# Merged down projection, weights placed anew and a reordered drain in a one-layer language-model tower

## The chip, the cores and the metric

The kernel runs on one core of one Trainium2 chip. The metric is device time of one execution in microseconds. TensorE (PE in the profile), VectorE (DVE), ScalarE (ACT) and GpSimd (POOL) run their own instruction streams and meet through semaphores; SyncE (SP) issues the loads and stores.

## The reference

```
h = embedding(x) + lora_A[x] @ lora_B                       # 16 x 128 tokens, width 256
h = h + gated_linear_attention(layernorm(h))                # 4 heads, chunks of 64
h = h + ffn(layernorm(h))

def ffn(inputs):                                            # E = 8 experts, each owns 1/8 of the positions
    gate = einsum("becd,edf->becf", x, w1)                  # d = 256, f = 704
    up   = einsum("becd,edf->becf", x, w3)
    out  = einsum("becf,efd->becd", silu(gate) * up, w2)
```

All of it is float32.

## The kernel before

Every float32 operand of a matmul is split in a high part, which ACT makes by a copy to the matmul's rounded float32 type, and a remainder, raw minus high part, which DVE or POOL makes by a subtraction. A product is then three matmuls: high by high, low by high, high by low (`split_mm`, lines 1159 to 1161).

**Attention.** The 16 sequences go in NP = 8 pairs through a software pipeline, `step(i)`. In step i the first norm of pair i + 1 (`en`), the projections of pair i (`fw`), the values and gating of pair i - 1 (`bk`) and the output projection of pair i - 2 (`cc`) are worked on. PE opens a step by transposing the normed tokens (line 1312); that writes PSUM bank 3 and waits until DVE's `o_low` has read the bank. Each engine's order is written by hand. DVE closes a step with `gated` (line 872), `first_normed` (two TENSOR_SCALAR, line 845, SBUF to SBUF), `gated_qk`, `o_low` (line 878).

In steps 3 to 7 POOL also splits one chunk each of expert 0's weights (`split_first`, lines 462 and 466), and a sixth chunk after the last step. In steps 3 to 5 the gather of a later pair's embedding rows stands ahead of the split on POOL; in steps 6 and 7 there is nothing left to gather.

**Drain.** After the last step, with L = 7 and M = 6, the last two pairs are finished: scores and values of L, gating of M and L, output projections of M and L, second norm of M and L, transposes, and the split x2 for the experts. Head scales (`head_scales`, lines 491 and 494 on POOL) and SiLU (line 587 on ACT) feed `gated`.

**Experts.** For each of 8 experts the hidden width 704 is cut in FC = 6 chunks (five of 128, one of 64). PE alternates `up(e, c)` (12 matmuls, 6 for the last chunk) with `down(e, c - 2)`. `down` has, for each half of the tokens, three matmuls of 256 columns: hidden high by w2 high, hidden high by w2 low (lines 1463, 1464), and hidden low by w2 high (line 1466); chunk 5 packs the hidden remainder into spare rows and has two. The sums stand in 256 columns of a bank of their own (`y_ps[s][t]`). Meanwhile ACT and POOL split the next expert's w1 and w3, ACT and DVE its w2. DVE's `result` (line 1111), in chunk 2 of the next expert, adds the residual to both halves. Expert 7's halves are finished singly.

Of the kernel before, what the change touches and what calls it, by code (L numbers as in the profile page):

```python
# [21 lines left out]
NV = H * DV  # L22
# [19 lines left out]
PAD = 16  # L42
# [25 lines left out]
def layer_kernel(nc, ids, table, w_attn, w_o, low_rank, g_norm, w13, w2,  # L68
# [5 lines left out]
    with ctx:  # L74
# [8 lines left out]

        ident = sb("ident", [P, P])
# [21 lines left out]
        wa_hi = sb("wa_hi", [P, KT, WCOLS - RANK], f32r)  # L106
        wa_lo = sb("wa_lo", [P, KT, WCOLS - RANK], f32r)
# [14 lines left out]
        ids_f = sb("ids_f", [P, B])  # L122
# [79 lines left out]
        y_done = sem("y_done")  # L202
# [69 lines left out]

        def chunk13(c):
            return (c * C13, C13 if c < FC - 1 else T13)
# [4 lines left out]
        def split2(c):  # L279

            return slice(W13 + PAD + c * D, W13 + PAD + (c + 1) * D) if isinstance(c, int) else bass.ds(c * D + (W13 + PAD), D)
# [143 lines left out]
        def _(pool):  # L425
# [32 lines left out]
            def split_first(c):  # L458

                cols = first13(c)  # L460
                pool.wait_ge(w13_hi_done, c + 1)
                nc.gpsimd.tensor_tensor(e_lo[:, cols], raw[0][:, cols],
                                        e_hi[:, cols].bitcast(f32), ALU.subtract).then_inc(w13_lo_done, 1)
                cols, own = first2(c), split2(c)
                pool.wait_ge(w2_hi_done, c + 1)
                nc.gpsimd.tensor_tensor(e_lo[:, own], raw[0][:, cols], e_hi[:, own].bitcast(f32),
                                        ALU.subtract).then_inc(w2_lo_done, 1)
# [36 lines left out]
            def step(i):  # L504
# [8 lines left out]
                if first_chunk(i - 1):  # L513
                    split_first(i - 3)
# [11 lines left out]
            split_first(FC - 1)  # L526
            for t in range(2):
                head_scales(NP - 1, t)
            wait_apart(pool, mv2_done, NP - 1, pool_passed)
# [18 lines left out]
        def _(act):  # L548
# [52 lines left out]
            def split_high(i):  # L601
                c = i - 2
                act.wait_ge(raw13a_in[0], 16)
                act.wait_ge(raw13b_in[0], 16)
                act.wait_ge(raw2_in[0], 16)
                copy(e_hi[:, first13(c)], raw[0][:, first13(c)]).then_inc(w13_hi_done, 1)
                cols, own = first2(c), split2(c)
                copy(e_hi[:, own], raw[0][:, cols]).then_inc(w2_hi_done, 1)
# [44 lines left out]
            def step(i):  # L653
# [18 lines left out]
                if opened(fw):  # L672
                    act.wait_ge(wa_v_in, 16)
                    copy(wa_hi[:, :, WQKG - RANK:], wa_raw[:, :, WQKG:]).then_inc(wa_hi_done, 1)
                    act.wait_ge(wa_g_in, 16)
                    copy(wa_hi[:, :, WQK - RANK:WQKG - RANK], wa_raw[:, :, WQK:WQKG]).then_inc(wa_hi_done, 1)
# [11 lines left out]
                if late(fw):  # L688
                    decays(fw)
                    square(bk, 1)  # L690
                    v_copy(fw, 0)
                    second_normed(cc)
                    v_copy(fw, 1)
                    x2_high(cc)
                    table_set(TABLE_SILU)
                    split_high(i)
# [25 lines left out]
            square(L, 0)  # L722
            square(L, 1)
# [34 lines left out]
            def w2_high(e, s, c):  # L758
# [4 lines left out]
                copy(e_hi[:, split2(c)], raw[1 - s][:, a:a + n]).then_inc(w2_hi_done, 1)  # L763
# [28 lines left out]
        def _(dve):  # L792
# [23 lines left out]
            def wa_low(part, cols):  # L816
                dve.wait_ge(wa_hi_done, part)
                own = slice(cols.start - RANK, cols.stop - RANK)
# [110 lines left out]
            def second_norm(j):  # L929
                need(dve, mv2_done, j)  # L930
                wait_apart(dve, h2_done, j + 1, dve_passed)
                norm_stats(h2, 0, stats2, bn2_done)
                need(dve, shift2_done, j)
# [43 lines left out]
            wa_low(1, slice(RANK, WQK))  # L977
# [26 lines left out]
            def step(i):  # L1004
# [14 lines left out]
                if opened(fw):  # L1019
                    wa_low(2, slice(WQKG, WCOLS))  # L1020
                    wa_low(3, slice(WQK, WQKG))
# [8 lines left out]
                if on(cc):  # L1030
                    second_residual(cc)
                    second_norm(cc)
# [41 lines left out]
            o_low(L, 0)  # L1074
            o_low(L, 1)
            second_residual(M)
            second_norm(M)
# [74 lines left out]
        def _(pe):  # L1152
# [10 lines left out]

            COL_Q, COL_K, COL_G, COL_V = 0, D, 2 * D, 2 * D + NV
# [245 lines left out]
            scores(L)  # L1410
            xt2(M - 1)
            o_transpose(M, 0)
# [38 lines left out]
            def down(e, s, c, halves=(0, 1)):  # L1451
                n = e * FC + c
                a = split2(c).start
                pe.wait_ge(hlo_done, n + 1)
                pe.wait_ge(w2_lo_done, n + 1)
                if c == 0:
                    need(pe, y_done, e - 1)
                for t in halves:
                    w = slot(c) + t * P
                    h, y = slice(w, w + P), y_ps[s][t][:, 0:D]  # L1460
# [83 lines left out]
```

## Time and profile before

| | us |
|---|---|
| median of 3 runs (lowest, highest) | 263.26 (263.23, 263.36) |
| the profiled execution | 263.36 |
| its span | 261.6 |
| PE / DVE / ACT / POOL busy in the span | 244.4 / 193.0 / 187.0 / 123.5 |
| attention and drain, up to the experts' first matmul | 165.8 |
| experts | 95.8 |

1.8 us of the profiled execution lie outside the span. Durations of single matmuls overlap, since PE is pipelined: what one costs is the distance from its start to the next one's. The TensorE clock is granted in full in every slice.

### The profile page before, as it was taken

Reading aid. Unit: us, or ns where it says so; the run is one execution under the profiler, and the core shown is the slowest. Engines: PE = TensorE matmul, PEld = TensorE weight load, DVE = VectorE, ACT = ScalarE, POOL = GpSimd, SP = SyncE. Lnnn points to the kernel's source line nnn. Section 1 sums busy time; section 2 is a strip of 40 time slices with the busy share of each in tenths; the row PEclk is TensorE's granted clock in tenths of the full one; section 3 lists DMA queues with packets and bytes.
Section 4 is the critical chain, followed back from the end, with each engine's and each line's share of the span. In section 5 each row is a group of like instructions: output and inputs, shape, how many; then the busy total and the mean of one; then the engine's idle time right before and its main releaser. Section 6 shows DMA issues by size and latency. Waiting matters only on the chain. (4 is left out here: it accounts for less than half of the span.)

```text
span 261.6 us, 5914 instructions
## 1 busy us (share of the span) xinstructions
PE 244.4 (93%) x1912; PEld 227.0 (87%) x1912; DVE 193.0 (74%) x446; ACT 187.0 (71%) x388; POOL 123.5 (47%) x150
## 2 busy tenths in 40 slices
PE   5699997999999999989989988999999999999994
PEld 5586886988989989879879777899999999999994
DVE  5648898897887978978977786566676667677653
ACT  2466877697796885956956864888787788778741
POOL 3424335174480761803804340276666767676500
PEclk9999999999999999999999999999999999999999
DMA  4697265103120121001001001694849595650211
GB/s 124 96 330 284 45 244 142 41 4 43 43 36 8 43 43 40 2 0 43 0 0 43 0 1 44 213 353 120 295 141 335 178 322 183 239 203 0 84 40 40
DMA packets 11673, 29.06 MB, mean 111 GB/s; under 512 B 1408, under 2 KB 6272, under 8 KB 11648
## 3 DMA queue, kind: packets, MB, share of 16 engines
q1 hardware_dynamic: 10880, 26.51, 29.4%
q0 software_dynamic: 768, 2.23, 5.1%
q8 instruction: 15, 0.25, 0.4%
q14 instruction: 10, 0.08, 0.1%
HBM read 24.54 MB, written 4.19 MB: 110 GB/s over the span
## 5 line engine op out<-in xcount | busy, mean ns | idle before, releaser
L539 POOL TENSOR_TENSOR e_lo<-raw,e_hi 128x512 fp32r<-128x512 f32 (+1 forms) x42 | 54.8, 1312 | 29.8 <-ACT e_hi L550 29.6
L1159 PE MATMUL bank<-x_hi,e_hi 128*128 128x256 f32 x176 | 48.7, 277 | 0.1
L1161 PE MATMUL bank<-x_hi,e_lo 128*128 128x256 f32 x176 | 48.6, 276 | 0.0
L1160 PE MATMUL bank<-x_lo,e_hi 128*128 128x256 f32 x176 | 48.6, 276 | 0.0
L550 ACT ACTIVATE e_hi<-raw 128x512 fp32r<-128x512 f32 (+2 forms) x96 | 47.2, 498 | 0.0
L1123 DVE TENSOR_TENSOR bank<-am,bank 128x256 f32<-128x256 f32 (+1 forms) x48 | 20.6, 429 | 24.9 <-ACT am L772 23.1
L550 ACT ACTIVATE o_hi<-bank 128x256 fp32r<-128x256 f32 (+1 forms) x64 | 28.0, 437 | 7.7 <-DVE bank L1123 4.5
L1159 PEld LDWEIGHTS bank<-x_hi,e_hi 128*128 128x128 f32 x176 | 33.0, 188 | 0.3 <-DVE x_lo L1095 0.3
L1161 PEld LDWEIGHTS bank<-x_hi,e_lo 128*128 128x128 f32 x176 | 33.0, 188 | 0.0
L1160 PEld LDWEIGHTS bank<-x_lo,e_hi 128*128 128x128 f32 x176 | 33.0, 188 | 0.0
L772 ACT ACTIVATE am<-bank 128x256 f32<-128x256 f32 (+1 forms) x48 | 18.3, 382 | 17.2 <-PE bank L1161 16.7
L1463 PE MATMUL bank<-e_hi,o_hi 128*128 128x256 f32 x96 | 26.6, 281 | 0.7 <-DVE o_hi L1131 0.7
L1159 PE MATMUL bank<-wa_hi,x_hi 128*128 128x512 f32 x64 | 26.6, 416 | 0.6 <-DVE wa_lo L819 0.4
L1464 PE MATMUL bank<-e_lo,o_hi 128*128 128x256 f32 x96 | 26.5, 280 | 0.0
L1161 PE MATMUL bank<-wa_hi,x_lo 128*128 128x512 f32 x64 | 25.2, 394 | 0.0
L1160 PE MATMUL bank<-wa_lo,x_hi 128*128 128x512 f32 x64 | 25.1, 393 | 0.0
L553 ACT ACT_TABLE_LOAD x18 | 23.1, 1283 | 1.1 <-PEq L1534 0.8
L450 POOL DMA_INDIRECT Hres<-table,ids_ok x16 | 16.8, 1047 | 14.2 <-DMA raw<-w_attn 7.7
L1466 PE MATMUL bank<-e_hi,o_lo 128*128 128x256 f32 x80 | 22.4, 280 | 0.0
L481 POOL TENSOR_SCALAR veps<-mv 128x2 f32<-128x2 f32 x6 | 1.2, 193 | 44.8 <-DVE mv L840 44.8
L1131 DVE TENSOR_TENSOR o_lo<-bank,o_hi 128x256 fp32r<-128x256 f32 x40 | 17.0, 425 | 5.7 <-ACT o_hi L550 2.3
L872 DVE SCALAR_TENSOR_TENSOR og<-bank,rr,sg 128x128 f32<-128x128 f32 x64 | 18.0, 344 | 2.0 <-POOL rr L494 1.9
(131 smaller groups left out, 690.1 us busy)
## 6 DMA issues: line engine op xcount, KB each, us to landing
raw<-w SPq DMA_DIRECT2D x16, 768.0 KB, 5.6
raw<-w SPq DMA_DIRECT2D x8, 640.0 KB, 4.6
sg<-scratch SPq DMA_DIRECT2D x8, 256.0 KB, 4.6
scratch<-h SPq DMA_DIRECT2D x14, 128.0 KB
out<-v_sb SPq DMA_DIRECT2D x7, 256.0 KB, 4.1
raw<-w_attn SPq DMA_DIRECT2D x2, 512.0 KB, 6.2
raw<-w_attn SPq DMA_DIRECT2D x1, 528.0 KB, 4.8
raw<-w_o SPq DMA_DIRECT2D x1, 512.0 KB, 3.9
```

The source lines that it names most:

```text
L539: nc.gpsimd.tensor_tensor(e_lo[:, a:a + n], raw[1 - s][:, a:a + n], e_hi[:, a:a + n].bitcast(f32), ALU.subtract).then_inc(w13_lo_done, 1)
L550: return nc.scalar.activation(dst, src, ACT.Copy)
L553: act.add_instruction(mybir.InstLoadActFuncSet(name=nc.get_next_instruction_name(), engine=mybir.EngineType.Activation, act_func_set_id=n))
L772: nc.scalar.activation(s_act[0:r, w:w + ET], gu_ps[c % 3][0:r, 0:ET], ACT.Silu).then_inc(act_done, 1)
L872: last = nc.vector.scalar_tensor_tensor(og[:, t, cols], o_bank(j, t)[:, cols], rr[:, t, h:h + 1], sg[:, t, cols], ALU.mult, ALU.mult)
L1123: nc.vector.tensor_tensor(product(c), s_act[0:r, w:w + ET], up, ALU.mult).then_inc(mul_done, 1)
L1159: mm(out, wh, xh, start=k == 0, stop=False)
L1160: mm(out, wh, xl, start=False, stop=False)
L1161: last = mm(out, wl, xh, start=False, stop=k == n - 1)
L1463: mm(y, h_hi[:, h], e_hi[:, a:a + D], start=c == 0, stop=False)
L1464: last = mm(y, h_hi[:, h], e_lo[:, a:a + D], start=False, stop=c == FC - 1)
L1466: last = mm(y, h_lo[:, h], e_hi[:, a:a + D], start=False, stop=False)
```

## The change

Seven edits, in three groups.

1. *Down projection.* w2's high part and remainder stand side by side in one tile, `e_w2[:, c, 0:2, :]`. For experts 0 to 6, hidden high times both is one matmul of 512 columns: the sum of the remainders lands in columns 256 to 511 of the same bank. `result` has two more DVE adds for it.
2. *Placement.* Gaps of 32 columns stand between K and G and at the end of `wa_hi` and `wa_lo`; `e_hi` has a gap of 48, `e_lo` none, `ids_f` moves between tiles. No instruction is added by it.
3. *Order.* POOL's `split_first` waits for `xn_done`, that is for DVE's `first_normed` of the step before; the sixth split goes behind the last two head scales. On ACT in the last step the SiLU table load goes ahead of the second norm, and the last high split from ahead of `o_high(M, 0)` to behind `square(L, 0)`. On DVE `second_residual(M)` goes ahead of `o_low(L, 1)`, and `close_h2(0)` between the statistics and the aggregate of M. On PE `o_transpose(M, 0)` goes ahead of `xt2(M - 1)`.

```diff
@@ buffers
-        e_hi = sb("e_hi", [P, RAW + 2 * PAD], f32r)
-        e_lo = sb("e_lo", [P, RAW + 2 * PAD], f32r)
+        e_hi = sb("e_hi", [P, W13 + 48], f32r)
+        e_w2 = sb("e_w2", [P, FC, 2, D], f32r)
+        ids_f = sb("ids_f", [P, B])
+        e_lo = sb("e_lo", [P, W13], f32r)
-        wa_hi = sb("wa_hi", [P, KT, WCOLS - RANK], f32r)
+        wa_hi = sb("wa_hi", [P, KT, WCOLS - RANK + 2 * PADW], f32r)
...
+        COL_Q, COL_K, COL_G, COL_V = 0, D, 2 * D + PADW, 2 * D + PADW + NV
@@ POOL, step(i) and after the steps
                 if first_chunk(i - 1):
+                    pool.wait_ge(xn_done, i + 1)
                     split_first(i - 3)
...
+            for t in range(2):
+                head_scales(NP - 1, t)
             split_first(FC - 1)
-            for t in range(2):
-                head_scales(NP - 1, t)
@@ DVE, result
-                    last = nc.vector.tensor_tensor(y_out[:, s, t * D:(t + 1) * D], y_ps[s][t][:, 0:D],
-                                                   h_res[:, s, t * D:(t + 1) * D], ALU.add)
+                    nc.vector.tensor_tensor(y_out[:, s, t * D:(t + 1) * D], y_ps[s][t][:, 0:D],
+                                            h_res[:, s, t * D:(t + 1) * D], ALU.add).then_inc(y_high_done, 1)
+                for t in range(2):
+                    dve.wait_ge(y_high_done, 2 * e + t + 1)
+                    last = nc.vector.tensor_tensor(y_out[:, s, t * D:(t + 1) * D], y_out[:, s, t * D:(t + 1) * D],
+                                                   y_ps[s][t][:, D:2 * D], ALU.add)
                 last.then_inc(y_done, 1)
@@ PE, down
-                    mm(y, h_hi[:, h], e_hi[:, a:a + D], start=c == 0, stop=False)
-                    last = mm(y, h_hi[:, h], e_lo[:, a:a + D], start=False, stop=c == FC - 1)
-                    if c < FC - 1:
-                        last = mm(y, h_lo[:, h], e_hi[:, a:a + D], start=False, stop=False)
+                    if e < E - 1:
+                        last = mm(y[:, 0:2 * D], h_hi[:, h], e_w2[:, c, :, :].rearrange("p w d -> p (w d)"),
+                                  start=first, stop=final)
+                    else:
+
+                        mm(y[:, 0:D], h_hi[:, h], e_w2[:, c, 0, :], start=first, stop=False)
+                        last = mm(y[:, 0:D], h_hi[:, h], e_w2[:, c, 1, :], start=False, stop=final)
+                    if not final:
+                        last = mm(y[:, 0:D], h_lo[:, h], e_w2[:, c, 0, :], start=False, stop=False)
```

How the rows stand, by three places. Names are those of the tiles: o_hi and o_lo hold the hidden part in the experts (`h_hi`, `h_lo`), x2 the tokens, and bank3 and bank4 are an expert's sums.

PE in the experts, one `down` of expert 0 with the last matmul of an `up` before it. Before:

```order
L1161 MATMUL bank1<-x2_hi,e_lo 128x256
L1463 MATMUL bank3<-e_hi,o_hi 128x256
L1464 MATMUL bank3<-e_lo,o_hi 128x256
L1466 MATMUL bank3<-e_hi,o_lo 128x256
L1463 MATMUL bank4<-e_hi,o_hi 128x256
L1464 MATMUL bank4<-e_lo,o_hi 128x256
L1466 MATMUL bank4<-e_hi,o_lo 128x256
```

The same place in the change:

```order
L1175 MATMUL bank1<-x2_hi,e_lo 128x256
L1476 MATMUL bank3<-e_w2,o_hi 128x512
L1483 MATMUL bank3<-e_w2,o_lo 128x256
L1476 MATMUL bank4<-e_w2,o_hi 128x512
L1483 MATMUL bank4<-e_w2,o_lo 128x256
```

Six matmuls of 256 columns became two of 512 and two of 256; the columns streamed are as many.

ACT from the last values copy of the last step into the drain (sq is `square`, xn `second_normed`, sg SiLU, o_hi `o_high`, x_hi `x2_high`). Before:

```order
L597 ACTIVATE xn<-h,shift,rstd 128x256 x2
L550 ACTIVATE v_sb<-bank 128x512
L550 ACTIVATE x_hi<-bank 128x2x8x32
L553 ACT_TABLE_LOAD
L550 ACTIVATE e_hi<-raw 128x256 x2
L550 ACTIVATE o_hi<-bank 128x512
L569 ACTIVATE sq<-bank 128x512 x2
L587 ACTIVATE sg<-bank 128x512
```

In the change:

```order
L560 ACT_TABLE_LOAD
L604 ACTIVATE xn<-h,shift,rstd 128x256 x2
L557 ACTIVATE v_sb<-bank 128x512
L557 ACTIVATE x_hi<-bank 128x2x8x32
L557 ACTIVATE o_hi<-bank 128x512
L576 ACTIVATE sq<-bank 128x512
L557 ACTIVATE e_hi<-raw 128x256
L557 ACTIVATE e_w<-raw 128x256
L576 ACTIVATE sq<-bank 128x512
L594 ACTIVATE sg<-bank 128x512
```

The table load went up three instructions, and the two split copies went from ahead of both squares to between them.

DVE later in the drain (h is `second_residual(M)`, Hres `close_h2`). Before:

```order
L872 SCALAR_TENSOR_TENSOR og<-bank,rr,sg 128x128 x4
L878 TENSOR_TENSOR o_lo<-bank,o_hi 128x512 x2
L926 TENSOR_TENSOR h<-Hres,bank 128x512
L832 BN_STATS stats<-h 128x6 x2
L840 BN_AGGR mv<-stats 128x2 x2
L1081 TENSOR_TENSOR Hres<-Hres,bank 128x256
```

In the change:

```order
L878 SCALAR_TENSOR_TENSOR og<-bank,rr,sg 128x128 x4
L884 TENSOR_TENSOR o_lo<-bank,o_hi 128x512
L932 TENSOR_TENSOR h<-Hres,bank 128x512
L884 TENSOR_TENSOR o_lo<-bank,o_hi 128x512
L838 BN_STATS stats<-h 128x6 x2
L1089 TENSOR_TENSOR Hres<-Hres,bank 128x256
L846 BN_AGGR mv<-stats 128x2 x2
```

The residual went ahead of the second `o_low`, and one `close_h2` between statistics and aggregate.

## Rows read from the trace of the kernel before

**Rows 1.** Busy time of each engine by stretch of the span (columns: stretch and length, then each engine's busy us and instructions, TensorE clock, DMA)

```profile
77.37:94.81 17.44, 17.31 (x131) 15.66 (x131) 14.63 (x33) 13.80 (x25) 9.40 (x15) 1.00 0.15 32
...
94.81:113.53 18.72, 17.35 (x132) 15.54 (x131) 16.12 (x34) 14.60 (x26) 9.04 (x14) 1.00 0.11 24
...
113.53:132.30 18.77, 17.53 (x130) 15.66 (x131) 15.97 (x34) 13.94 (x24) 7.30 (x12) 1.00 0.05 15
...
165.82:254.74 88.92, 88.92 (x774) 88.92 (x775) 58.30 (x148) 67.83 (x177) 54.83 (x42) 1.00 0.57 196
```

**Rows 2.** Timeline of DVE and POOL (start us, us, engine, line, operation, count)

```profile
92.02 0.79 DVE L845 TENSOR_SCALAR xn<-Hres,mv,rstd 128x256 f32 x2
...
94.52 1.30 POOL L462 TENSOR_TENSOR e_lo<-raw,e_hi 128x512 fp32r<-128x512 f32 x1
...
95.69 0.69 DVE L878 TENSOR_TENSOR o_lo<-bank,o_hi 128x512 fp32r<-128x512 f32 x1 [1.09 <-ACT o_hi L550]
...
109.40 1.29 POOL L462 TENSOR_TENSOR e_lo<-raw,e_hi 128x512 fp32r<-128x512 f32 x1
...
109.46 2.12 DVE L845 TENSOR_SCALAR xn<-Hres,mv,rstd 128x256 f32 x2
```

**Rows 3.** Timeline of PE, the rows with a wait ahead of them

```profile
113.53 0.63 PE L1312 MATMUL bank<-ident,xn 128*128 128x128 f32 x4 [1.25 <-DVE o_lo L878]
...
147.62 2.05 PE L1219 MATMUL bank<-v_sb,am 128*128 128x128 f32 x16 [0.37 <-DVE am L855]
...
155.50 0.66 PE L1253 MATMUL bank<-ident,og 128*128 128x128 f32 x4 [0.78 <-DVE og L872]
...
163.09 0.66 PE L1202 MATMUL bank<-ident,xn 128*128 128x128 f32 x4 [0.82 <-ACT xn L597]
```

**Rows 4.** Timeline of ACT and DVE in the drain

```profile
147.47 1.28 ACT L553 ACT_TABLE_LOAD   x1
...
148.76 0.72 ACT L550 ACTIVATE e_hi<-raw 128x256 fp32r<-128x256 f32 x2
...
150.49 0.69 DVE L863 TENSOR_REDUCE ss<-sq 128x4 f32<-128x512 f32 x1 [1.28 <-ACT sq L569]
...
152.68 1.13 DVE L872 SCALAR_TENSOR_TENSOR og<-bank,rr,sg 128x128 f32<-128x128 f32 x4
...
158.26 0.69 DVE L878 TENSOR_TENSOR o_lo<-bank,o_hi 128x512 fp32r<-128x512 f32 x1 [2.09 <-ACT o_hi L550]
...
158.87 0.68 DVE L926 TENSOR_TENSOR h<-Hres,bank 128x512 f32<-128x512 f32 x1
```

**Rows 5.** Timeline of PE: first and last matmuls of unbroken series

```profile
103.89 0.28 PE L1159 MATMUL bank<-x_hi,wa_hi 128*128 128x256 f32 x1
...
105.25 0.39 PE L1159 MATMUL bank<-wa_hi,x_hi 128*128 128x512 f32 x1
...
107.77 0.39 PE L1161 MATMUL bank<-wa_hi,x_lo 128*128 128x512 f32 x1
...
124.12 0.40 PE L1159 MATMUL bank<-wa_hi,x_hi 128*128 128x512 f32 x1
...
126.69 0.40 PE L1161 MATMUL bank<-wa_hi,x_lo 128*128 128x512 f32 x1
...
220.11 0.28 PE L1463 MATMUL bank<-e_hi,o_hi 128*128 128x256 f32 x1
...
220.81 0.28 PE L1159 MATMUL bank<-x_hi,e_hi 128*128 128x256 f32 x1
```

**Rows 6.** Timeline of DVE and PE around the result of one expert

```profile
206.33 0.75 DVE L1111 TENSOR_TENSOR v_sb<-bank,sg 128x256 f32<-128x256 f32 x2
...
208.06 0.42 DVE L1131 TENSOR_TENSOR o_lo<-bank,o_hi 128x256 fp32r<-128x256 f32 x1
...
209.24 0.43 DVE L1123 TENSOR_TENSOR bank<-am,bank 128x256 f32<-128x256 f32 x1 [0.76 <-ACT am L772]
...
210.01 0.28 PE L1463 MATMUL bank<-e_hi,o_hi 128*128 128x256 f32 x1
```

More of the change, by code:

```diff
@@ L41 @@
 RAW = W13 + FC * D
-PAD = 16
+PADW = 32
 BLK = 32
@@ L201, in layer_kernel @@
         res_in = [sem(f"res_in{s}") for s in range(2)]
-        y_done = sem("y_done")
+        y_high_done, y_done = sem("y_high_done"), sem("y_done")
         stored = [sem(f"stored{s}") for s in range(2)]
@@ L277, in chunk2, with split2 @@
             return (W13 + c * D, D)
-        def split2(c):
-            return slice(W13 + PAD + c * D, W13 + PAD + (c + 1) * D) if isinstance(c, int) else bass.ds(c * D + (W13 + PAD), D)
+        def split2(c, low):
+            if isinstance(c, int):
+                return e_w2[:, c, low, :]
+            return e_w2[:, bass.ds(c, 1), low, :].rearrange("p o d -> p (o d)")
         def rows2(c):
@@ L606, in split_high @@
                 copy(e_hi[:, first13(c)], raw[0][:, first13(c)]).then_inc(w13_hi_done, 1)
-                cols, own = first2(c), split2(c)
-                copy(e_hi[:, own], raw[0][:, cols]).then_inc(w2_hi_done, 1)
+                copy(split2(c, 0), raw[0][:, first2(c)]).then_inc(w2_hi_done, 1)
             def x_high(j):
@@ L762, in w2_high @@
                 act.wait_ge(down_done, e * FC + c + 1)
-                copy(e_hi[:, split2(c)], raw[1 - s][:, a:a + n]).then_inc(w2_hi_done, 1)
+                copy(split2(c, 0), raw[1 - s][:, a:a + n]).then_inc(w2_hi_done, 1)
             def expert(e, s, before=True, after=True):
@@ L814, in _, with wa_low @@
             wo_scaled, wo_hi_done = sem("wo_scaled"), sem("wo_hi_done")
-            def wa_low(part, cols):
+            def wa_low(part, cols, at):
                 dve.wait_ge(wa_hi_done, part)
-                own = slice(cols.start - RANK, cols.stop - RANK)
+                own = slice(at, at + cols.stop - cols.start)
                 nc.vector.tensor_tensor(wa_lo[:, :, own], wa_raw[:, :, cols],
@@ L974, in one_normed @@
                                         ALU.subtract, ALU.mult).then_inc(done, 1)
-            wa_low(1, slice(RANK, WQK))
+            wa_low(1, slice(RANK, WQK), COL_Q)
             open_lr_low(0)
@@ L1019, in step @@
                 if opened(fw):
-                    wa_low(2, slice(WQKG, WCOLS))
-                    wa_low(3, slice(WQK, WQKG))
+                    wa_low(2, slice(WQKG, WCOLS), COL_V)
+                    wa_low(3, slice(WQK, WQKG), COL_G)
                     first_residual(en)
@@ L1410, in _ @@
             scores(L)
+            o_transpose(M, 0)
             xt2(M - 1)
-            o_transpose(M, 0)
             values(L, 0)
@@ L1457, in down @@
                     need(pe, y_done, e - 1)
+                first, final = c == 0, c == FC - 1
                 for t in halves:
                     w = slot(c) + t * P
[L1460 to L1466 removed]
+                    h, y = slice(w, w + P), y_ps[s][t]
+                    if e < E - 1:
[6 more added lines that the diff above has]
+                        last = mm(y[:, 0:D], h_lo[:, h], e_w2[:, c, 0, :], start=False, stop=False)
                 return last
```

33 lines of the change are left out of this document (16 added, 17 removed).

## The prediction

> **What bounds the kernel now.** I read the page first: PE is busy 93% of the span, at the full clock in every slice. Then the busy time by stretch, to see where PE is full and where it isn't. In the experts' stretch PE is busy 88.92 us of 88.92: that stage is worth exactly what its matmuls cost. A plain attention step is 17.44 us long with PE busy 17.31, also full. But the next two steps are 18.72 and 18.77 us with about the same PE work, 17.35 and 17.53 [rows 1]. So there are holes in PE's stream, and the list of waits by line and the timeline of PE place them: 1.25 us ahead of the transposes that open step 6, 0.78 ahead of `o_transpose(L, 1)` and 0.82 ahead of `xt2(M)` in the drain [rows 3]; a step after the first, PE idles 18.77 - 17.53 = 1.24 us again. The reader should see that a term of the sum is either matmul spacing or one of these holes; work of other engines counts only where it ends in one.
>
> **The two steps that are 1.3 us too long.** The hole is put down to DVE's `o_low`, but DVE is in order, so I looked at what stands ahead. In the plain step DVE's two normed instructions take 0.79 us together, and POOL's split begins 1.7 us after they are over, behind its gathers. In step 5, which closes at 109, POOL has no gather left: its split starts at 109.40, DVE's normed pair at 109.46, and the pair takes 2.12 us [rows 2]. 2.12 less 0.79 is 1.33 us, the length of the hole and of the excess of the step; the other step repeats it. The new wait on `xn_done` holds POOL's split back until the pair is done, about 0.9 us. Queued behind the split on POOL are `second_rstd` and `head_scales`, whose inputs come with the next step; the ones who wait for the split are PE's first expert and SP's refill, over 30 us away. Next in line on DVE after the pair are `gated_qk` and `o_low`. In the plain step the second `o_low`, 0.69 us, ran beside POOL's split and was not stretched [rows 2], so the later split should do no harm there. In the other steps the wait is met before POOL reaches it. Saved: 18.72 - 17.44 + 18.77 - 17.44 = 2.6 us [rows 1]. Bounds: 2.3 (PE's idle time in the two, 1.37 and 1.24, less the plain step's 0.13 each) and 2.7 (twice 1.33).
>
> The Trainium skill (SBUF — State Buffer, Who interferes with whom) has this as a lock: a tensor_scalar in a two-port mode and a GpSimd instruction exclude each other for a whole instruction, and an instruction with at most one SBUF input outside those modes is not touched. By that rule the split moved in the drain costs DVE nothing either, since `gated` and `o_low` each read one tensor from SBUF and one from PSUM; had they been held, it would be the second rival below.
>
> **Drain, first hole (0.78 us).** PE waits for `gated(L, 1)`. Behind it stands a chain: `square(L, 0)` on ACT, its sum on DVE, the head scale on POOL, `gated(L, 0)` on DVE, `gated(L, 1)`. Before, ACT does the table load (1.28 us) and two split copies (0.72) between `x2_high` and that square, and DVE idles 1.28 us for it, until 150.49; gated follows at 152.68 [rows 4]. In the change the load is over early, and `square(L, 0)` can start as soon as its values are there, 1.2 us earlier; the sixth POOL split stands no longer ahead of the head scales. DVE has `gated(M, 1)` ahead of the sum, and that slips by 0.6 us (see below), so the sum starts not 1.3 but about 0.7 us earlier, and with the old durations both gated follow, and PE's transposes at about 154.8 instead of 155.50. What comes late instead: `second_normed(M - 1)` and with it `xt2(M - 1)`, by the load's 1.28 us. PE does `o_transpose(M, 0)` meanwhile and gets to its values at 147.62 only, where it waited for the masked scores [rows 3]: by the chain xt2 is issued just before. `x2_low`, and behind it `gated(M, 1)`, slip 0.6 us, still ahead of PE's transposes of it. Without that cover it costs up to 1.3 us. I take 0.7; bounds 0 and 0.8.
>
> **Drain, second hole (0.82 us).** DVE idles 2.09 us for ACT's o_hi copy, then does `o_low(L, 1)` and only then the residual of M [rows 4]. The residual needs the same matmul that ACT's copy waits for, so in the change it runs in the idle time, and all that follows starts 0.6 us earlier (158.26 to 158.87, one instruction's spacing). The aggregate, too, used to wait for its statistics with nothing to do; `close_h2(0)`, itself on the later chain, fills that. So the aggregate of M comes 0.8 us earlier, with it `xt2(M)`, and the chain of L over `close_h2(1)`, which stood behind both, has as much to give. The experts start 0.8 us earlier. Bounds 0.6 (the spacing alone) and 0.82 (the hole).
>
> **Merged matmuls.** Six spacings of `down` take 0.70 us (220.11 to 220.81). The nearest rows for 512 columns are the gate and value projections: 0.229 us each in one series (105.25 to 107.77, eleven) and 0.234 in another (124.12 to 126.69, eleven). Rows for 256 columns are 0.113 (103.89 to 105.25, twelve) and `down`'s own 0.70 / 6 = 0.117 [rows 5]. So one of 512 is two of 256: a full chunk becomes 2 x 0.229 to 0.234 + 2 x 0.117 = 0.69 to 0.70. Over 7 experts of 6 chunks that is 0 to 0.5 us; should the new places bring the fast level, 6 x 0.113 = 0.68, it is 1.1; at 0.236 for one of 512 it is a loss of 0.1. I take 0.35, near the level most rows show.
>
> The Trainium skill (TensorE: Matmul & The Clock Gate, Back-to-back issue gap) puts the isolated gap at N/2.4 + 2.5 ns. An estimate by that rule is 2.5 ns for each of 84 merged pairs, 0.2 us, and the sum would be 259.1. The rows are 5 to 8% slower per column than it says.
>
> **Two more adds.** `result` takes 0.75 us for two adds [rows 6]; the two new ones take as much, seven times, 5.3 us of DVE work. The wait on `y_high_done` is met, since the other half's add lies between. Queued behind it is the product of chunk 3: it and its remainder end at 208.48 + 0.75 = 209.23, and PE's `down` reads that at 210.01, after `up` of chunk 5 [rows 6]. 0.8 us stay free. One chunk later DVE has an idle wait of 0.76 us ahead of its product (209.24), which takes up the delay. The store and the residual load behind it have a whole expert. Cost: nothing, as long as the 1.53 us ahead of `down` cover it; uncovered, 0.75 for each expert.
>
> **Placement.** Nothing here shows what the address of an operand does: the same instructions with the same tiles run at 0.229 in one step and at 0.234 in the next [rows 5]. 192 matmuls of 512 columns read `wa`, and 192 of 256, for which I take the two levels 0.113 and 0.117; at half and half, all to the fast ones saves 96 x 5 + 96 x 4 ns = 0.9 us, all to the slow ones costs as much. I take 0.
>
> **Sum.** 2.6 + 0.7 + 0.8 + 0.35 = 4.45 us off the profiled execution's own 263.36 (its span and 1.8 us around it, which I leave) gives 258.9. That execution is 0.1 above the median of the runs shown; I stay at 258.9.
>
> **Rivals.**
> - *Parts of the drain don't arrive* (table load ahead of the norm uncovered, or another wait behind the gap), or the placement lands on the slow level: one of them takes 0.8 to 1.6 back, 259.7 to 260.5. For it: chains over four engines, each link of which I moved. 20%.
> - *The moved split on POOL stretches DVE in the drain*, or the stretched pair had another cause than POOL's split: the first costs 1.5 us (POOL's two instructions of about 0.75) and gives 260.4, the second leaves the 2.6, so 261.5. Against it: the pair is stretched where the starts coincide and nowhere else. 6%.
> - *The fast level everywhere*: 0.75 more in `down` and 0.9 in the projections, 257.3. For it: such a level exists [rows 5], and the merged stream is new. 10%.
> - *Slower*: the two adds end up in PE's stream. DVE's order puts them ahead of chunk 3's product; if that remainder is more than 1.53 us late at `down`, each expert pays. It decides from there; paid in full (7 x 0.75) the sum is 264.2, 0.8 us slower than before. Against it: the 0.8 us that stay free after the shift. 4%.
>
> **How the numbers follow.** The forecast, 258.0 to 259.5, has 60%. The range for 8 in 10 takes in most of the fast and of the first rival: 257.2 to 260.8. What a measurement can tell from no change is 0.2%, 0.5 us: faster 0.94, same 0.02, slower 0.04.
>
> **What the new profile would show.** Steps from 94.8 on all 17.4 to 17.5 us, the normed pair 0.8 us in each and POOL's split behind it; no wait ahead of the transposes of steps 6 and 7. PE's wait ahead of `o_transpose(L, 1)` under 0.2 us. The aggregate of M 1.5 us earlier against the start of the drain. In the experts PE busy throughout, the merged matmuls 0.229 to 0.234 us apart, `result` 1.5 us long and no wait of `down` for DVE. I am wrong if a wait for DVE appears once per expert, or if the matmul spacing moves by more than 2% either way: with PE full nearly throughout, 2% is some 4 us.

## The result, and the profile after

| kernel | median us | runs from .. to | ratio to before, 95% interval |
|---|---|---|---|
| before | 263.25 | 263.11 .. 263.36 (4) | |
| the change | 261.0 | 260.88 .. 261.09 (4) | 0.9908 [0.9896, 0.992] |

The forecast was 258.9 us, with a range of 257.2 to 260.8. The change is faster, but by 2.25 us and not by 4.4. The profiled execution took 260.94 us, its span is 259.2.

I compared by stage first. Busy time by stretch, the kernel after; the stretches are the three attention steps, the drain, and the experts up to PE's one wait for DVE in the last of them; the first three answer to [rows 1]:

```profile
77.37:94.79 17.42, 17.29 (x133) 15.56 (x131) 14.63 (x33) 13.83 (x25) 9.37 (x15) 1.00 0.15 32
94.79:112.10 17.31, 17.18 (x131) 15.49 (x131) 14.59 (x33) 13.72 (x25) 8.92 (x14) 1.00 0.11 25
112.10:129.47 17.37, 17.25 (x132) 15.55 (x131) 14.58 (x33) 13.74 (x25) 7.28 (x13) 1.00 0.06 16
...
129.47:161.84 32.37, 31.29 (x247) 27.70 (x245) 25.32 (x58) 22.09 (x42) 8.53 (x17) 1.00 0.09 26
...
161.84:254.74 92.90, 92.90 (x709) 88.85 (x709) 74.38 (x165) 68.51 (x181) 53.15 (x42) 1.00 0.54 188
```

The same last two stretches before:

```profile
132.30:165.82 33.52, 31.02 (x245) 27.71 (x245) 25.14 (x58) 21.15 (x40) 8.44 (x16) 1.00 0.09 25
...
165.82:257.15 91.33, 91.33 (x793) 91.12 (x793) 59.59 (x151) 69.05 (x181) 54.83 (x42) 1.00 0.55 191
```

The steps that took 18.72 and 18.77 us [rows 1] take 17.31 and 17.37, and the drain 32.37 where it took 33.52.
So the experts begin at 161.84 and not at 165.82, 3.98 us earlier. But up to PE's wait in the last of them they take 92.90 where they took 91.33, and PE is busy all of it, as before. **1.6 us are lost inside the experts with no wait at all.** A list of waits can't show that; the matmuls themselves must be slower. The groups of PE by line do show it. Before, in the experts (the tail of a row is count, then busy us and mean ns of one, then idle time):

```profile
L1159 PE MATMUL bank<-x_hi,e_hi 128*128 128x256 f32 x176 | 48.7, 277 | 0.1
...
L1464 PE MATMUL bank<-e_lo,o_hi 128*128 128x256 f32 x93 | 25.7, 280 | 0.0
```

and after ("e_w" is `e_w2`, "o_hi" and "o_lo" are `h_hi` and `h_lo`; the other two lines of `up`, L1174 and L1175, read the same 280):

```profile
L1173 PE MATMUL bank<-x_hi,e_hi 128*128 128x256 f32 x167 | 46.7, 280 | 0.0
L1476 PE MATMUL bank<-e_w,o_hi 128*128 128x512 f32 x84 | 30.7, 397 | 0.0
L1483 PE MATMUL bank<-e_w,o_lo 128*128 128x256 f32 x80 | 22.4, 281 | 0.0
```

The matmuls of `up` (x with the first weights) went from 276 or 277 ns to 280. The change doesn't touch them. A mean of 280 is a mixture: single ones are 276 or 281, and 276 goes with starts 0.1133 us apart, 281 with 0.1177. I call these the fast and the slow level; the granted clock is 1.00 at both. The fast one is the 0.113 of [rows 5]. The 0.117 that `down` has there is something else: its six starts are 0.118, 0.114, 0.118, 0.117, 0.121 and 0.119 us apart, unevenly, and the `up` behind it is at 0.1133. The timeline of PE after, over one `down` and the `up` behind it (only the first matmul of each three of `up` is shown):

```profile
177.74 0.39 PE L1476 MATMUL bank<-e_w,o_hi 128*128 128x512 f32 x1
177.97 0.28 PE L1483 MATMUL bank<-e_w,o_lo 128*128 128x256 f32 x1
178.09 0.40 PE L1476 MATMUL bank<-e_w,o_hi 128*128 128x512 f32 x1
178.32 0.28 PE L1483 MATMUL bank<-e_w,o_lo 128*128 128x256 f32 x1
178.44 0.28 PE L1173 MATMUL bank<-x_hi,e_hi 128*128 128x256 f32 x1
...
179.85 0.40 PE L1476 MATMUL bank<-e_w,o_hi 128*128 128x512 f32 x1
```

The first matmul of 512 columns takes 0.23 us to the next start, the second 0.235, and the two of 256 take 0.118; the chunk takes 178.44 - 177.74 = 0.70 us, as six of 256 did [rows 5]. The twelve matmuls of `up` behind it take 179.85 - 178.44 = 1.41 us, where the same twelve took 1.36 (218.04 to 218.75 is a `down`, 216.68 to 218.04 the `up` before it):

```profile
216.68 0.28 PE L1159 MATMUL bank<-x_hi,e_hi 128*128 128x256 f32 x1
...
218.04 0.28 PE L1463 MATMUL bank<-e_hi,o_hi 128*128 128x256 f32 x1
...
218.75 0.28 PE L1159 MATMUL bank<-x_hi,e_hi 128*128 128x256 f32 x1
```

After the last chunk of an expert, two matmuls of 512 and no remainder, `up` is back at 1.36 us (176.38 to 177.74):

```profile
175.91 0.63 PE L1476 MATMUL bank<-e_w,o_hi 128*128 128x512 f32 x2
176.38 0.28 PE L1173 MATMUL bank<-x_hi,e_hi 128*128 128x256 f32 x1
```

Summed over all spacings, the 528 matmuls of `up` take 61.6 us after and 60.0 before, and `down`'s chunks the same 0.70 to 0.71. That is the loss.

What I had feared of DVE is there, and hidden. `result` takes twice 0.74 us, and it pushes the remainder of the second weights (L1112) to where POOL's split has just begun:

```profile
203.02 0.74 DVE L1121 TENSOR_TENSOR v_sb<-bank,sg 128x256 f32<-128x256 f32 x2
203.68 0.74 DVE L1125 TENSOR_TENSOR v_sb<-v_sb,bank 128x256 f32<-128x256 f32 x2
204.47 1.29 POOL L546 TENSOR_TENSOR e_lo<-raw,e_hi 128x512 fp32r<-128x512 f32 x1 [0.77 <-ACT e_hi L557]
204.67 1.38 DVE L1112 TENSOR_TENSOR e_w<-raw,e_w 128x256 fp32r<-128x256 f32 x1
...
206.59 1.30 POOL L546 TENSOR_TENSOR e_lo<-raw,e_hi 128x512 fp32r<-128x512 f32 x1 [0.83 <-ACT e_hi L557]
206.63 1.54 DVE L1112 TENSOR_TENSOR e_w<-raw,e_w 128x256 fp32r<-128x256 f32 x1
```

1.38 and 1.54 us for an instruction that is 0.42 long otherwise. The Trainium skill (SBUF — State Buffer, Who interferes with whom) says that a DVE instruction with two SBUF inputs contends with a GpSimd instruction that reads SBUF; this one reads `raw` and `e_w2`, and the trace agrees. PE didn't wait for any of it.

### The profile page after: what moved, and what is told of

Same layout as the page of the kernel before. It is cut to its first block, busy times and chain, and to the rows that moved or that the text cites. A ratio compares the mean times of both kernels' runs of the same rounds, so it can differ in the third digit from the quotient of the medians.

```text
span 259.2 us, 5769 instructions
## 1 busy us (share of the span) xinstructions
PE 245.9 (95%) x1828; PEld 224.4 (87%) x1828; DVE 205.1 (79%) x460; ACT 186.2 (72%) x388; POOL 121.4 (47%) x150
## 4 chain that ended last, share of the span: by engine, by line
PE 79%; DVE 6%; ACT 4%; issue 2%; POOL 0%; DVEq 0%; POOLq 0%
PE bank L1173 17%; PE bank L1174 17%; PE bank L1175 17%; PE bank L1476 8%; PE bank L1231 5%; PE bank L1483 3%; PE bank L1290 3%; PE bank L1265 2%; PE bank L1324 1%; DVE og L878 1%; PE bank L1273 1%; ACT L560 1%; PE bank L1214 1%; PE bank L1350 1%; PE bank L1366 1%
## 5 line engine op out<-in xcount | busy, mean ns | idle before, releaser
L546 POOL TENSOR_TENSOR e_lo<-raw,e_hi 128x512 fp32r<-128x512 f32 (+1 forms) x42 | 53.2, 1266 | 32.9 <-ACT e_hi L557 32.8
L1173 PE MATMUL bank<-x_hi,e_hi 128*128 128x256 f32 x176 | 49.3, 280 | 0.1
L1174 PE MATMUL bank<-x_lo,e_hi 128*128 128x256 f32 x176 | 49.2, 280 | 0.0
L1175 PE MATMUL bank<-x_hi,e_lo 128*128 128x256 f32 x176 | 49.2, 280 | 0.0
L1174 PEld LDWEIGHTS bank<-x_lo,e_hi 128*128 128x128 f32 x176 | 33.0, 188 | 0.3
L1175 PEld LDWEIGHTS bank<-x_hi,e_lo 128*128 128x128 f32 x176 | 33.0, 188 | 0.0
L1476 PE MATMUL bank<-e_w,o_hi 128*128 128x512 f32 x84 | 30.7, 397 | 0.0
L1112 DVE TENSOR_TENSOR e_w<-raw,e_w 128x256 fp32r<-128x256 f32 x42 | 30.1, 716 | 0.2
L557 ACT ACTIVATE e_hi<-raw 128x512 fp32r<-128x512 f32 (+2 forms) x48 | 28.2, 587 | 0.0
L1175 PE MATMUL bank<-wa_hi,x_lo 128*128 128x512 f32 x64 | 25.3, 395 | 0.0
L1174 PE MATMUL bank<-wa_lo,x_hi 128*128 128x512 f32 x64 | 25.3, 395 | 0.0
L1483 PE MATMUL bank<-e_w,o_lo 128*128 128x256 f32 x80 | 22.4, 281 | 0.0
L557 ACT ACTIVATE e_w<-raw 128x256 fp32r<-128x256 f32 (+1 forms) x48 | 19.6, 409 | 0.0
```

The costliest lines, as they stand in the source:

```text
L546: nc.gpsimd.tensor_tensor(e_lo[:, a:a + n], raw[1 - s][:, a:a + n], e_hi[:, a:a + n].bitcast(f32), ALU.subtract).then_inc(w13_lo_done, 1)
L557: return nc.scalar.activation(dst, src, ACT.Copy)
L1112: nc.vector.tensor_tensor(split2(c, 1), raw[1 - s][:, a:a + n], split2(c, 0).bitcast(f32), ALU.subtract).then_inc(w2_lo_done, 1)
L1173: mm(out, wh, xh, start=k == 0, stop=False)
L1174: mm(out, wh, xl, start=False, stop=False)
L1175: last = mm(out, wl, xh, start=False, stop=k == n - 1)
```

## The experiments

Theory A: matmuls of 256 columns run at one of two spacings, and a stream carries its level along; the merged `down` (512, 256, 512, 256 columns) leaves it at the slow one. Rival B: the new places of the experts' weights are behind it. Rival C: DVE's added work is. All kernels of a group ran on one chip beside the kernel before (263.4 to 263.5).

| run | median us | runs from .. to | ratio to before, 95% interval |
|---|---|---|---|
| e1, order alone | 259.48 | 259.21 .. 260.04 | 0.9852 [0.9837, 0.9867] |
| e2, change, not merged | 258.33 | 258.23 .. 259.09 | 0.9803 [0.979, 0.9815] |
| e3, remainder first | 261.46 | 261.34 .. 262.86 | 0.9932 [0.9913, 0.9951] |
| e4, second adds left out | 260.95 | 260.88 .. 261.63 | 0.9908 [0.9894, 0.9922] |
| e5, 512, 512, 256, 256 | 259.24 | 258.74 .. 259.31 | 0.9828 [0.9812, 0.9845] |
| e6, remainder widened | 267.66 | 267.35 .. 268.7 | 1.017 [1.0149, 1.0191] |
| e7, merged in chunks 0 and 5 | 261.49 | 261.26 .. 262.07 | 0.9919 [0.9903, 0.9934] |
| e8, as e2, no gaps in `wa` | 260.04 | 258.13 .. 261.71 | 0.9847 [0.9799, 0.9896] |
| e9, as e8, chunk 0 as in e5 | 258.56 | 258.43 .. 258.87 | 0.9818 [0.9805, 0.983] |
| e10, merge and adds alone | 265.21 | 264.96 .. 266.87 | 1.0077 [1.0056, 1.0098] |
| e11, experts' weights in their new places alone | 262.26 | 262.05 .. 265.95 | 0.9957 [0.9944, 0.997] |
| e12, e2 again | 258.37 | 258.25 .. 259.45 | 0.9818 [0.9803, 0.9833] |
| e13, 512, 256, 256, 512 | 259.90 | 259.74 .. 260.11 | 0.987 [0.9854, 0.9887] |

**The parts apart: e1, e2, e10.** e1 is the kernel before with the new order and nothing else (the wait on `xn_done`, the split behind the head scales, table load, `split_high`, `second_stats`, `o_transpose`).

> The kernel before with the third group of edits alone (waits and order on POOL, ACT, DVE and PE); down projection, result and placement as before. My theory: the edits of order gave all that was gained, and gained more than the whole change shows. The experts began 3.98 us earlier in the profile (161.84 against 165.82), so 263.25 - 3.98 = 259.3 us, with `up` in the experts at 0.113 us a matmul, as before. Rival, that the gain came from the placement or the merge: 262 or more.

e2 is the change with this edit and without the two second adds:

```diff
-                    if e < E - 1:
-                        last = mm(y[:, 0:2 * D], h_hi[:, h], e_w2[:, c, :, :]...,
-                                  start=first, stop=final)
-                    else:
-                        mm(y[:, 0:D], h_hi[:, h], e_w2[:, c, 0, :], start=first, stop=False)
-                        last = mm(y[:, 0:D], h_hi[:, h], e_w2[:, c, 1, :], start=False, stop=final)
+                    mm(y[:, 0:D], h_hi[:, h], e_w2[:, c, 0, :], start=first, stop=False)
+                    last = mm(y[:, 0:D], h_hi[:, h], e_w2[:, c, 1, :], start=False, stop=final)
```

> The changed kernel with the merge undone and no second pair of adds: placement and order stay. Theory A: the 512-column matmuls of `down` leave PE's stream at the slower of two levels (0.118 instead of 0.113 us for 256 columns), which then holds through the following `up`; without them `up` is at 0.113 throughout, and `down` too, as in expert 7 of the changed kernel, which isn't merged. Then `up` gives back 1.5 us and `down` 6 x 0.113 = 0.68 instead of 0.706 a chunk, 42 x 0.026 = 1.1 us: 261.0 - 2.6 = 258.4. Theory B, the places of e_hi, e_lo and e_w2 make `up` slow: it stays at 0.118 in most chunks, 260.5 to 261. Theory C, DVE's extra work: see the run without the adds; here it would also give about 259.4.

e10 is the opposite: the order of before, with `e_w2`, the merged matmuls and the second adds.

> The kernel before, with the second weights in their new place, the merged matmuls and the second adds, in the order of before and without the gaps in the attention weights. Theory A, the merge loses its time inside the experts whatever the order ahead of them: 261.0 plus the 4.0 that the order alone gave, 265.0. Rival, the loss comes of the merge together with the earlier arrival of the drain: the merge alone is then worth what was predicted, 263.4 - 0.35 = 263.1.

Measured 259.48, 258.33 and 265.21. The order alone gives 4.0 us; the merge takes 2.7 back from what the change would be without it (261.0 - 258.33), and on the old kernel it makes things slower by 1.8 (265.21 - 263.43). Against e11 (below), which has the same places and the same order, it is 2.95 slower. It loses whatever stands ahead. In e2 both `up` (L1169) and `down` (L1472, L1474) are at the fast level:

```profile
L1169 PE MATMUL bank<-x_hi,e_hi 128*128 128x256 f32 x176 | 48.7, 277 | 0.1
...
L1472 PE MATMUL bank<-e_w,o_hi 128*128 128x256 f32 x96 | 26.1, 276 | 0.0
L1474 PE MATMUL bank<-e_w,o_lo 128*128 128x256 f32 x80 | 22.1, 276 | 0.0
```

e2 has the places of the change and its `up` is fast, so rival B falls. `down` was at 280 before, a chunk of it at 0.708 us and here at 0.680, while `up` is at 1.36 in both. So the new places are themselves worth 1.15 us (e1 less e2). They are those of `e_hi`, `e_lo` and `e_w2` together; which of them does it is not shown. The gaps in `wa` have no part in it: e11, without them, gains as much (263.43 - 262.26 = 1.17). The forecast had that at nothing.

**DVE's adds: e4.** The change without its last two adds per expert (the second half of the sum stays out of the output):

```diff
-                for t in range(2):
-                    dve.wait_ge(y_high_done, 2 * e + t + 1)
-                    last = nc.vector.tensor_tensor(y_out[...], y_out[...], y_ps[s][t][:, D:2 * D], ALU.add)
```

> The changed kernel without the two further adds of `result`: the sum of the remainders in columns 256 to 511 is left out of the output. Theory A (the level is set by PE's own sequence): DVE's adds cost nothing and the time stays at 261.0, with `up` at 0.118 in the same chunks; DVE's w2 subtraction goes back to 0.42 us. Theory C (DVE's adds, and its w2 subtraction that came to lie beside POOL's split, slow the stream): `up` goes back to 0.113, 259.4.

260.95: the adds cost nothing, and rival C falls. Without them DVE's subtraction L1112 is at 0.42 us again, and `up` is still at 1.41 us for twelve in the same chunks.

**Which order of widths does it: e3, e5, e13, e6.** e3 puts the remainder ahead of the merged matmul in chunks 1 to 4.

```diff
+                    if e < E - 1 and 0 < c < FC - 1:
+                        mm(y[:, 0:D], h_lo[:, h], e_w2[:, c, 0, :], start=False, stop=False)
                     ... merged matmul, remainder behind it in the other chunks ...
```

> The changed kernel with the remainder matmul (256 columns) ahead of the merged one (512) in chunks 1 to 4 of experts 0 to 6, so that `down` ends on 512 columns there; chunk 0 as in the change. In the changed kernel `up` was fast only behind chunk 5, whose `down` has 512-column matmuls alone. Theory A, in the form that the last matmuls of `down` set the level for the next `up`: `up` is at 0.113 behind chunks 1 to 5 and at 0.118 behind chunk 0; of the 1.5 us about 1.2 come back: 259.8. If any alternation of 512 and 256 sets the slow level, or DVE or the placement do: 261.0.

261.46: no gain, so the last width ahead of `up` doesn't decide. Here even the `up` behind the last chunk stayed slow. e5 does both merged matmuls first:

```diff
+                    for t in halves: mm(y_ps[s][t][:, 0:2 * D], h_hi[...], e_w2[:, c, :, :]..., start=first, stop=final)
+                    if not final:
+                        for t in halves: mm(y_ps[s][t][:, 0:D], h_lo[...], e_w2[:, c, 0, :], start=False, stop=False)
```

> The change, with the two merged matmuls of a chunk's two token tiles ahead of its two remainder matmuls (512, 512, 256, 256 columns) where the change has 512, 256, 512, 256. Theory A, any chunk of down that holds both widths puts the matmuls of up behind it on the slow level (0.118 us for 256 columns, not 0.113): 261.0, as the change. Rival, it is the switch from 256 back to 512 columns inside the chunk, which is now gone: up back at 0.113, 1.5 us less, 259.5.

259.24: my first wording (any chunk of both widths) falls, and the rival of a switch back holds. Same instructions, same addresses, another order, 1.8 us. The timeline of PE in e5, over twelve `up`, the first `down` of all, and the next twelve `up` (x2 is two matmuls):

```profile
164.97 0.28 PE L1173 MATMUL bank<-x_hi,e_hi 128*128 128x256 f32 x1
...
166.39 0.63 PE L1473 MATMUL bank<-e_w,o_hi 128*128 128x512 f32 x2
166.85 0.40 PE L1478 MATMUL bank<-e_w,o_lo 128*128 128x256 f32 x2
167.09 0.28 PE L1173 MATMUL bank<-x_hi,e_hi 128*128 128x256 f32 x1
...
168.45 0.62 PE L1473 MATMUL bank<-e_w,o_hi 128*128 128x512 f32 x2
```

The `up` behind it takes 168.45 - 167.09 = 1.36, the later ones 1.36 to 1.37. The `up` ahead of it takes 166.39 - 164.97 = 1.42: this execution began the experts on the slow level, though nothing of `down` had run yet, and the first chunk in the order 512, 512, 256, 256 ended it. e13 then asks whether one return from 256 to 512 is enough. It writes chunks 1 to 4 as 512, 256, 256, 512 and leaves chunk 0 alternating:

```diff
+                    low_ahead = e < E - 1 and t == 1 and not first and not final
+                    if low_ahead:
+                        mm(y[:, 0:D], h_lo[:, h], e_w2[:, c, 0, :], start=False, stop=False)
```

> The change, with the widths in chunks 1 to 4 of each expert in the order 512, 256, 256, 512 (the second token tile's remainder ahead of its merged matmul); chunk 0 stays 512, 256, 512, 256. Theory A1, it is the return from 256 to 512 columns inside the chunk that leaves the stream slow: up slow as in the change, 261.0. Rival A2, it takes the strict alternation: chunks 1 to 4 leave it fast as 512, 512, 256, 256 does, and only the chunk behind chunk 0 is slow: 259.2 + 7 x 0.07 = 259.7.

259.90, as A2 says: one return to 512 does not leave the slow level, and the wording of a switch back falls too. It takes the strict alternation. The timeline has both cases within 4 us:

```profile
178.51 0.28 PE L1173 MATMUL bank<-x_hi,e_hi 128*128 128x256 f32 x1
...
179.92 0.40 PE L1479 MATMUL bank<-e_w,o_hi 128*128 128x512 f32 x1
180.16 0.28 PE L1486 MATMUL bank<-e_w,o_lo 128*128 128x256 f32 x1
180.28 0.28 PE L1477 MATMUL bank<-e_w,o_lo 128*128 128x256 f32 x1
180.40 0.39 PE L1479 MATMUL bank<-e_w,o_hi 128*128 128x512 f32 x1
180.63 0.28 PE L1173 MATMUL bank<-x_hi,e_hi 128*128 128x256 f32 x1
...
182.00 0.39 PE L1479 MATMUL bank<-e_w,o_hi 128*128 128x512 f32 x1
```

e13, too, began the experts on the slow level, and its first mirrored chunk ended it. Behind the alternating chunk 0, twelve matmuls of `up` in 179.92 - 178.51 = 1.41; behind the mirrored chunk in 182.00 - 180.63 = 1.37. e6 takes the mix away altogether:

```diff
-                        last = mm(y[:, 0:D], h_lo[:, h], e_w2[:, c, 0, :], start=False, stop=False)
+                        last = mm(y[:, 0:2 * D], h_lo[:, h], e_w2[:, c, :, :]..., start=False, stop=False)
```

> The change, with the remainder matmul of each chunk widened to the same 512 columns as the merged one (it adds the product of both remainders to the second sum, a term the kernels otherwise leave away). Down then holds one width only. That is 70 matmuls with 256 columns more, at 0.113 us 7.9 us more work. Theory A, the mix of widths makes up slow: up at 0.113 in all experts, down at 0.226 for 512 columns, and the time is that of the version without merged matmuls and 7.9, 258.3 + 7.9 = 266.3. Rival, matmuls of 512 columns as such slow what follows: up at 0.118 (1.3 more) and down at 0.235 (154 x 0.009 = 1.4 more), 269.

267.66, between the two. `up` is at 276 to 278 ns, as A says, so a matmul of 512 columns does not slow what follows. e6 has the banks and the operands of `down` in the order of the change, and only the width of the remainder differs: it is the mix of widths that slows `up`, and not the order of banks or operands. The matmuls of 512 themselves are 0.225 to 0.236 apart, not 0.226 each: a chunk of four takes 179.72 - 178.80 = 0.92 us, 0.02 more than at the fast level.

```profile
178.80 0.39 PE L1476 MATMUL bank<-e_w,o_hi 128*128 128x512 f32 x1
...
179.72 0.28 PE L1173 MATMUL bank<-x_hi,e_hi 128*128 128x256 f32 x1
```

**Does the level last: e7, e8, e9, e11, e12.** e7 merges only in the first and last chunk (`if e < E - 1 and (first or final):`).

> The change, with the merged matmul only in the first and the last of the six chunks of each expert; the four between are three matmuls of 256 columns each. Theory A, local: only the up behind the first chunk (mixed widths) is slow, 7 x (0.053 + 0.017) = 0.5 us over the unmerged version's 258.3, so 258.8. Rival, the slow level once entered stays through the chunks of 256 columns until a chunk of 512 alone: up of four chunks (7 x 4 x 0.053 = 1.5) and down of four (7 x 4 x 0.027 = 0.75) are slow too, 260.6.

261.49, so the local form falls. `down` in chunks 1 to 4 (L1481, where 12 of the 68 are expert 7's) is the very instruction of e2, at 276 ns there and at 281 here:

```profile
L1173 PE MATMUL bank<-x_hi,e_hi 128*128 128x256 f32 x176 | 49.4, 281 | 0.1
...
L1481 PE MATMUL bank<-e_w,o_hi 128*128 128x256 f32 x68 | 19.0, 281 | 0.0
```

My price for the rival was short: counted fully it is 7 x (4.5 x 0.053 + 4 x 0.027 + 0.04) = 2.7 us over 258.3, 261.0; the 0.04 is `down` in chunks 0 and 5. Of the 0.5 us that are left, two of the six runs, with a granted clock of 0.993, carry a part (261.98 and 262.07; the other four are 261.26 to 261.54). e8 is e2 with `wa` placed as before:

> The change without merged matmuls and second adds, and with the attention weights placed without the gaps, as before; the experts' second weights stay in their new place and the order is the new one. The gaps made the gate and value projections slower by about 0.5 us and the query and key projections faster by about 0.4. Expected from that: 258.2, the same as the unmerged version with the gaps (258.3) within 0.2. Rival, the gaps do more than the projections' rows show (the experts' buffers lie elsewhere too): a difference of 0.5 us or more either way.

Its six runs are 261.71, 261.70, 258.13, 258.41, 258.28 and 261.67. That is neither answer, and the best evidence of all: one program, two times, 3.4 us apart, and none between. The groups of PE in its profiled execution, one of 261.7, with a granted clock of 0.997 over the span and of 1.00 in the experts:

```profile
L1169 PE MATMUL bank<-x_hi,e_hi 128*128 128x256 f32 x176 | 49.6, 282 | 0.1
...
L1472 PE MATMUL bank<-e_w,o_hi 128*128 128x256 f32 x96 | 26.6, 281 | 0.0
```

The same groups in e12 read 277 and 276, as in e2 above.
The experts hold 528 + 272 matmuls of 256 columns; at 4.4 ns each that is 3.5 us. In e8 the slow level is there from the first `up` of expert 0 on and stays for all eight experts: nothing in this run's stream of 256 columns ended it. Elsewhere such spacings do end there: in the kernel before, eight of 0.118 to 0.124 us follow on the first `up` matmul, and then the stream is at 0.1133, ahead of any `down`. e9 adds to e8 one chunk in e5's order per expert.

> As the version without merged matmuls and without the gaps (whose six runs fell into 258.1 to 258.4 and 261.7), but the first chunk of each expert's down is written as two merged matmuls of 512 columns and then two remainders of 256; the second adds are back. Theory A, the level is a state that the stream of matmuls carries along, and 512, 512, 256, 256 leaves it fast: every run near 258.3 + 7 x 0.013 = 258.4, none above 259. Rival, the level of the experts is fixed by something outside down (places, or how the drain ends) for the whole stage: again two groups of runs, 258.4 and 261.8.

All five runs 258.43 to 258.87, as A says. Five such runs could also be chance, 1 in 32 if e8's three of six are the odds, and e9's profiled execution began on the fast level; that one such chunk ends a slow level is what e5's rows show. e11 has before's order and matmuls, with the experts' weights in their new places alone; e12 repeats e2.

> The kernel before, with only the second weights (high part and remainder of a chunk side by side) in their new place: same matmuls, same order. Theory A, with the old places the matmuls of down have an uneven spacing of their own (0.113 to 0.121 us) and leave up fast behind them; with the new ones they keep the level at which the experts begin: 263.4 - 1.2 = 262.2 where that is fast, and 262.2 + 3.6 = 265.8 where it is slow, perhaps some runs of each. Rival, the place changes nothing: 263.4.

> The change without merged matmuls and second adds once more (258.3 in its first five runs). Theory A, it carries the level at which the experts begin through to the end: 258.3, but where a run should begin on the slow level, 261.8. Rival, with the gaps the start is always fast: all runs 258.2 to 259.1.

e11's runs are 262.05 to 262.47 five times and 265.95 once: both numbers of A. e12's are 258.25 to 258.62, and 259.45 at a granted clock of 0.993; with e2 that is ten of ten at the fast level, where e8, without the gaps, had three of six. That looks as if the gaps made the start fast, but the traces say no: e5 and e13 have the gaps and began on the slow level, e1 and e9 lack them and began on the fast one. So e2 had a fast start in all ten runs, but nothing shown here makes sure of it.

## Why the prediction was wrong

- **Two over-long steps, 2.6.** Right in its mechanism, and a little more than my upper bound of 2.7: 18.72 - 17.31 + 18.77 - 17.37 = 2.8 us. In step 5 DVE's normed pair takes 0.74 us where it took 2.12 [rows 2], and POOL's split follows it, after a wait of 0.85 for it. That `o_low` isn't stretched rested on 0.13 us beside the split (95.69 to 95.82) [rows 2]; in step 5 of the change the second half of `gated_qk`, at 110.67, runs beside it throughout and `o_low`, at 111.27, for 0.25 us, and both take 0.68.

```profile
109.42 0.74 DVE L851 TENSOR_SCALAR xn<-Hres,mv,rstd 128x256 f32 x2
...
110.23 1.29 POOL L469 TENSOR_TENSOR e_lo<-raw,e_hi 128x512 fp32r<-128x512 f32 x1 [0.85 <-DVE xn L851]
```

- **Drain, 0.7 + 0.8.** 1.15 us came, by the two windows above, and e1's drain is 32.37 too. The first hole is as forecast: PE's wait ahead of `o_transpose(L, 1)`, 0.78 [rows 3], is down to 0.10, and these transposes come 0.64 us earlier against the start of the drain. The moved split on POOL did DVE no harm there: `gated` beside it takes 1.13 us for four, as before. The second hole gave 0.5 and not 0.8: PE still waits 0.31 for ACT's `xn`, where it waited 0.82 [rows 3]. The aggregate of M comes 28.4 us after the start of the drain before and 27.0 after, the 1.5 us forecast. What follows on it took longer. ACT's `rstd` ends 0.17 us ahead of POOL's `shift` before, and 0.49 after, with POOL idle:

```profile
160.73 0.25 DVE L840 BATCH_NORM_AGGREGATE mv<-stats 128x2 f32<-128x6 f32 x2 [0.28 <-DVE stats L832]
...
161.34 0.20 ACT L735 ACTIVATE rstd<-veps 128x2 f32<-128x2 f32 x1
...
161.71 0.20 POOL L472 TENSOR_TENSOR shift<-minus_mean,rstd 128x2 f32<-128x2 f32 x1 [0.35 <-ACT rstd L735]
```

```profile
156.43 0.25 DVE L846 BATCH_NORM_AGGREGATE mv<-stats 128x2 f32<-128x6 f32 x2
...
157.04 0.20 ACT L741 ACTIVATE rstd<-veps 128x2 f32<-128x2 f32 x1
...
157.73 0.19 POOL L478 TENSOR_TENSOR shift<-minus_mean,rstd 128x2 f32<-128x2 f32 x1 [0.67 <-ACT rstd L741]
```

  That is the 0.32 us between 1.47 and 1.15. It is 0.49 in every kernel here with the new order and 0.17 in the three with the old one (before, e10, e11); why is open. The closing transposes, behind the chain of L, come 1.14 us earlier, as much as `xt2(M)`, and their wait of 0.21 was there before. PE's two waits after:

```profile
159.11 0.66 PE L1214 MATMUL bank<-ident,xn 128*128 128x128 f32 x4 [0.31 <-ACT xn L604]
159.98 0.86 PE L1441 MATMUL bank<-ident,xn 128*128 128x128 f32 x4 [0.21 <-DVE xn L981]
```

- **Two more adds, 0.** Right (e4), although they also stretched two other instructions of DVE per expert.
- **Merged matmuls, 0.35: this is the step that failed.** The chunk itself came out at 0.70 to 0.71, where I had 0.69 to 0.70; 0 us instead of 0.35 there. But the sum had no term for the 528 matmuls of `up` between the chunks. I took a spacing for a property of the row that it was read from, and let the merge act on `down` alone. I also read `down`'s uneven 0.117 as a level. The merge moved `up` from 1.36 to 1.41 in five of six chunks, 1.6 us. Measured, the experts give -1.6, not +0.35, and 4.45 becomes 2.8 + 1.15 - 1.6 = 2.35; the profiled executions differ by 2.42. The -1.6 is the merge and the new places together: e2 shows the merge alone at -2.7 (261.0 - 258.33), and the places at +1.15.
- **Placement, 0.** Wrong in its reason. I had weighed `wa`, where new levels of both widths cancelled out (the steps are as long with the gaps as without: 17.42 in e1), and not the places of the experts' weights, which are worth 1.15 without the merge and don't show with it.
- **The rivals.** None was this. "Placement on the slow level" came near in size, to 260.5, because it counted 384 attention matmuls and no expert's. The sentence that the prediction fails "if the matmul spacing moves by more than 2% either way" named the quantity: `up` moved by 3.9% in most chunks, and my range held no case for it.

The Trainium skill (TensorE: Matmul & The Clock Gate, Back-to-back issue gap) gives N/2.4 + 2.5 ns as the isolated gap, an estimate of 109 and 216 ns for the two widths. The rows show 113.3 or 117.7 and 226 or 235 for these pairs of weight load and matmul, 4 to 9% more (the prediction says 5 to 8% for its rows); on this kernel the difference between the levels is the whole question.

**Open:** why alternation leaves the slow level and e5's order does not, what sets the level at which the experts begin, why POOL's `shift` starts later with the new order, and PE's busy time in the drain, 0.3 us longer with it. No run here shows them.

## What to carry to other kernels

Where PE is full, price an edit on the matmuls behind it too: compare the spacing of instructions that were not touched. Where two widths alternate in a stream, try all of one width and then all of the other, and compare with leaving them unmerged. The shortest time here is the new order with `e_w2` and three matmuls per tile (e2, 258.33, ratio 0.9803); it keeps whatever level the experts begin on, and on the slow one I estimate 261.7, from e8's runs of 261.67 to 261.71. e9 (258.56) costs 0.2 us more and has one chunk per expert that ends a slow level.

## What the runs showed of the hardware

- Matmuls of 256 columns with a weight load each, at a granted clock of 1.00, run 0.1133 or 0.1177 us apart. In e8 the slow level lasts for the 800 matmuls of the experts; PE waits once in them, in the last expert. In the kernel before, eight spacings of 0.118 to 0.124 us at the start of the experts give way to 0.1133 ahead of any `down`.
- 512, 256, 512, 256 leaves the slow level behind it; 512, 512, 256, 256 (e5), 512, 256, 256, 512 (e13) and, in the change, 512, 512 leave the fast one. In e3 the 512, 512 behind 256, 512, 256, 512 did not. 512, 512, 256, 256 also turns a slow level into the fast one (e5's first chunk), and so does 512, 256, 256, 512 but for 0.01 us in twelve matmuls (e13).
- Of the same program, some runs take one level and some the other (e8 3 of 6, e11 1 of 6). A median over them says little; the list of runs does.
- One matmul of 512 columns is no faster than two of 256: 0.226 and 0.235 in turn against 2 x 0.1133.
- With both inputs in SBUF, DVE's subtraction of 256 columns takes 1.37 to 1.55 us beside POOL's split and 0.42 otherwise (change and e4).
